# A constant operand of TensorE is moved in SBUF: the negated identity lies behind the g tiles, at their remainder modulo 512 bytes

**Profile.** One profiled execution on the slowest core, in us unless ns is written; L12 is line 12 of the kernel. 1 busy time (PEld: TensorE's weight loads), 2 busy tenths in 40 slices (PEclk: granted clock), 3 DMA queues, 4 the chain that ended last, 5 costly groups with the idle time before them and its releaser, 6 DMA issues.

```text
span 4359.9 us, 105701 instructions
## 1 busy us (share of the span) xinstructions
PE 4270.2 (98%) x36300; PEld 4196.3 (96%) x36300; DVE 4235.2 (97%) x8731; ACT 3730.0 (86%) x5698; POOL 3399.6 (78%) x2464
## 2 busy tenths in 40 slices
PE   7999997999999999999999999999999999999999
PEld 6889887999999999999999999999999999999999
DVE  7999997999999989999999999999999899999999
ACT  6999998888888898888888888888888988888887
POOL 1222217998888889988888889988888899888887
PEclk9999998999999999999999999999999999999999
DMA  2222222000000020000000010000000100000001
GB/s 63 82 82 84 80 75 87 0 0 0 0 0 0 0 77 0 0 0 0 0 0 0 14 63 0 0 0 0 0 0 0 39 0 0 0 0 0 0 0 39
DMA packets 87707, 85.54 MB, mean 20 GB/s; under 512 B 4721, under 2 KB 87537, under 8 KB 87665
## 3 DMA queue, kind: packets, MB, share of 16 engines
q1 hardware_dynamic: 87664, 85.08, 6.2%
HBM read 51.51 MB, written 33.55 MB: 20 GB/s over the span
## 4 chain that ended last, share of the span: by engine, by line
PE 95%; ACT 3%; issue 1%; DVE 1%; DMA 0%; SPq 0%; POOL 0%; ACTq 0%; DVEq 0%; POOLq 0%
PE ps L482 60%; PE ps L501 19%; PE ps L429 5%; PE ps L464 3%; PE ps L515 2%; PE ps L406 2%; PE ps L417 2%; ACT state L593 1%; ACT g_hi L607 1%; PE ps L441 1%; PE ps L453 1%; ACT state L612 0%; ACT g_lo L619 0%; DVE x_sb L706 0%; ACT th L630 0%
## 5 line engine op out<-in xcount | busy, mean ns | idle before, releaser
L357 POOL TENSOR_TENSOR state<-state,th 128x1024 f32<-128x1024 f32 x960 | 2291.8, 2410 | 58.6 <-ACT th L630 58.6
L482 PE MATMUL ps<-w_hi,g_hi 128*128 128x256 f32 x7680 | 2228.6, 290 | 0.0
L482 PE MATMUL ps<-w_lo,g_hi 128*128 128x256 f32 x7680 | 2145.5, 279 | 0.0
L482 PE MATMUL ps<-w_hi,g_lo 128*128 128x256 f32 x7680 | 2143.4, 279 | 0.0
L812 DVE SCALAR_TENSOR_TENSOR state<-ps,rstd,c_bc 128x256 f32<-128x256 f32 x3712 | 1539.5, 477 | 36.0 <-PE ps L482 19.3
L482 PEld LDWEIGHTS ps<-w_hi,g_lo 128*128 128x128 f32 x7680 | 1452.9, 189 | 0.0
L607 ACT ACTIVATE g_hi<-ps 128x1024 fp32r<-128x1024 f32 x960 | 987.7, 1029 | 541.9 <-PE ps L501 541.9
L482 PEld LDWEIGHTS ps<-w_hi,g_hi 128*128 128x128 f32 x7680 | 1448.6, 189 | 0.0
L482 PEld LDWEIGHTS ps<-w_lo,g_hi 128*128 128x128 f32 x7680 | 1446.8, 188 | 0.0
L802 DVE BATCH_NORM_STATS2 st<-state 128x6 f32<-128x512 f32 x1920 | 1271.2, 704 | 15.2 <-ACT state L612 15.2
L501 PE MATMUL ps<-ident,state 128*128 128x128 f32 x7680 | 997.3, 273 | 24.1 <-ACT state L612 24.1
(11 more groups left out here) (80 smaller groups left out, 2537.0 us busy)
## 6 DMA issues: line engine op xcount, KB each, us to landing
xin<-in_x SPq DMA_DIRECT2D x64, 256.0 KB, 2.7
xres<-in_x SPq DMA_DIRECT2D x64, 256.0 KB, 2.7
x_scratch<-xres SPq DMA_DIRECT2D x64, 256.0 KB, 2.2
x_sb<-x_scratch SPq DMA_DIRECT2D x32, 512.0 KB, 8.7
out<-x_sb SPq DMA_DIRECT2D x32, 512.0 KB, 3.0
gw<-in_L_gnn_W SPq DMA_DIRECT2D x1, 256.0 KB, 2.7
a_bc<-in_L_gnn_a SPq DMA_DIRECT2D x1, 256.0 KB, 4.3
adj_i<-in_adj SPq DMA_DIRECT2D x1, 256.0 KB, 4.5
```

The costliest lines, as they stand in the source:

```text
L357: nc.gpsimd.tensor_tensor(state[:, j], state[:, j], th[:, j % TR], ALU.add).then_inc(f_u, 1)
L482: last = nc.tensor.matmul(ps[:, q + t // 2, t % 2 * C:(t % 2 + 1) * C], g[:, r, t, c], w[:, c], start=(c == 0 and n == 0), stop=(c == CB - ...
```

**Old kernel.**

| | before |
|---|---|
| median of 3 runs | 4361.22 us (4360.77 to 4362.36) |
| profiled execution | 4361.73 us, span 4359.9 us |
| TensorE products busy | 4270.2 us, 98% |
| TensorE weight loads busy | 4196.3 us, 96% |
| VectorE busy | 4235.2 us, 97% |
| ScalarE busy | 3730.0 us, 86% |
| GpSimd busy | 3399.6 us, 78% |
| mean granted TensorE clock | 0.993 |

**Computes.**

```python
def _L0_ffn_ref(x, ln_w, ln_b, W, b):
    def step(h, _):
        h = h + 0.01 * jnp.tanh(h)
        h = h * jax.nn.sigmoid(h)
        h = _layernorm(h, ln_w, ln_b)
        h = jnp.einsum('bsc,dc->bsd', h, W) + b     # C = 256
        return (h, None)
    x, _ = jax.lax.scan(step, x, None, length=30)
    return x

# x: (64, 256, 256) float32
x = x + _L0_gnn_ref(_layernorm(x), adj, gnn_W, gnn_a)   # graph attention, once
x = x + _L0_ffn_ref(_layernorm(x), ln_w, ln_b, W, b)    # 30 steps for each row
```

**Modification.** The tile `neg_ident` (128 partitions of 512 bytes) is allocated behind `g_lo`, and an unused tile of the same size takes its old place, so every tile from `avg` to `g_lo` stays where it was. `g_hi` and `g_lo` are 16,384 bytes a partition each, and each g block of 128 columns is 512 bytes, so `neg_ident` comes to the same remainder modulo 512 as all of them. The three tiles behind it (`x_shift`, `c_less_1`, `rstd_g`) move up by 512 bytes. No instruction is added, dropped or moved.

```diff
         ident = sb("ident", [P, P])
-        neg_ident = sb("neg_ident", [P, P], F32R)
+        spare_id = sb("spare_id", [P, P])
         avg = sb("avg", [P, P])
...
         g_hi = sb("g_hi", [P, GR, UT, CB, P], F32R)
         g_lo = sb("g_lo", [P, GR, UT, CB, P], F32R)
+        neg_ident = sb("neg_ident", [P, P], F32R)
         x_shift = sb("x_shift", [P, HALVES])
```

**Forecast.** TensorE was taken to bound the kernel where the change acts. The sum was 4361.2 us plus nothing, give or take run spread and slightly different engine interleaving: 4361 us predicted, range 4356 to 4366 us.

**After the run.** Run time went down by 0.63%.

The kernel after took 4333.99 us (median of four runs, 4332.61 to 4335.24) against 4361.35 us before: a ratio of 0.9937, with a 95% interval of 0.9925 to 0.9949. It is 27 us, or 0.63%, faster. The profiled execution took 4332.91 us with a span of 4331.1 us, 28.8 us less than the span before.

The account below looks back on a forecast made before the run.

Parts of the forecast that it names:

- What bounds the kernel: TensorE, whose products and transposes the chain never leaves, slot after slot, in the stretch shown.
- the subtracting product itself has nothing to give back: One product in each of 960 slots, 0.11 to 0.12 us, advances at its neighbours' pace; no gain expected.
- bounded it there at 5 us: Most the subtracting product could give back at the chain's 0.01 us resolution: 960 times 0.005 us, about 5 us.
- The row that told it: Chain rows: 15 products ahead of the subtracting product take 1.72 and 1.77 us; the unevenness was not put down to the address.
- The way to slower that was named: Identity's load or product collides with the read of `g_hi`, doubling 0.115 us: about 4472 us; slower by over 0.2%: 0.07.

**Why the prediction was wrong.**

It forecast no change, 4361 us within 4356 to 4366 us, and gave faster by over 0.2% a chance of 0.07. The kernel took 4333.99 us in place of 4361.35 us.

**What bounds the kernel was right.** TensorE's stream of products does, slot after slot, and the gain is all in it: its busy time fell by 29.2 us and the span by 28.8 us.

**That the subtracting product itself has nothing to give back was right too.** It takes 0.11 to 0.12 us of the chain before and 0.12 us after. The step from there to "the change has nothing to give" is the one that failed. The forecast looked for the price of the address at the instruction that reads the address, and bounded it there at 5 us. The price, 27.4 us by the medians, lies in the 24 products around it, which read nothing that moved.

**The row that told it was read and put aside.** The forecast saw 15 products in 1.72 us and in 1.77 us from slot to slot, noted that this "changes side from slot to slot while the address of the identity does not", and so cleared the address. But a cause that is the same in every slot can well make a result that changes from slot to slot, if what it does is flip a state. The stream of loads and products can go at two paces that both hold themselves, about 113 and 118 ns from one product to the next. Before, the pace flipped at 939 of 958 subtracting products; between them it held, over the transposes too. After, it flipped at 8 of 958 and stayed at the fast pace. Half of the slots were 0.08 us longer (3.82 against 3.74 us) and now nearly all are 3.75 us. That is 30 ns on average, 27.8 us over the 931 slots that hold no wait.

**The main cause** is the remainder of the negated identity's address modulo 128 bytes: it was 0, as that of the weight tiles that stream through TensorE while it is loaded, and is now 64, as that of the g tiles. With the identity at its new high place but back at 0 modulo 128 the kernel took 4361.5 us, at two such addresses. With it low in SBUF at 64 modulo 128, and the end tiles unmoved, it took 4332.9 us. Equality modulo 512 isn't needed: 64 modulo 512 gave 4333.4 us. Place, shifted tiles and mere chance are out.

**Why 64 is good here is shown only in part.** For the 24 products the runs decide: what costs is that the stationary g tiles and the moving w tiles have the same remainder modulo 128. With g tiles, w tiles and identity all at 0 the kernel took 4412.5 us, and with all at 64 4401.1 us; with g tiles and identity at 0 and the w tiles at 64 it took 4328.6 us. That the load of the identity is hindered by the same rule, while `w_hi` streams, is argued and not shown. In every fast kernel the identity has both another remainder than the w tiles and the same as the g tiles. The identity at a third remainder, or unlike g and w tiles that are equal, would be the test, and neither was run. Nor do the runs show that a number of hindered loads makes the flip: the other load beside the subtracting product, that of the next g tile while `g_hi` streams, has the remainder of `g_hi` in every kernel, fast or slow. What is shown is that with the g and w tiles apart the pace flips at the subtracting product where the identity is with the w tiles, also when it is loaded twice in a slot, and holds where it is with the g tiles. Why one such product flips a pace, no run here shows.

**The way to slower that was named** was that the identity at the g tiles' remainder would collide with `g_hi`, its own moving operand, and bring the time to about 4472 us. Nothing like that came. Something small is there. Timeline after, starts of products:

```profile
2011.03 0.28 PE L516 MATMUL ps<-g_hi,neg_ident 128*128 128x256 f32 x1
2011.15 0.28 PE L483 MATMUL ps<-w_hi,g_hi 128*128 128x256 f32 x1
2011.27 0.29 PE L483 MATMUL ps<-w_lo,g_hi 128*128 128x256 f32 x1
2011.39 0.28 PE L483 MATMUL ps<-w_hi,g_lo 128*128 128x256 f32 x1
2011.51 0.28 PE L483 MATMUL ps<-w_hi,g_hi 128*128 128x256 f32 x1
2011.62 0.28 PE L483 MATMUL ps<-w_lo,g_hi 128*128 128x256 f32 x1
2011.74 0.28 PE L483 MATMUL ps<-w_hi,g_lo 128*128 128x256 f32 x1
```

Four steps of 0.12 us from the subtracting product on, and then the steps are back at 0.11 to 0.12 us; a slot is 3.75 us where the fast slots of before were 3.74 us. Over the whole trace the medians of these four steps are 119, 118, 124 and 118 ns, and they are the same with g tiles and identity at 0 and w tiles at 64. What makes them wasn't tried.

The Trainium skill, "TensorE: Matmul & The Clock Gate", section "Back-to-back issue gap", says that in a stream of loads and products the spacing is set by both. These traces agree: the 24 products change pace, 113 against 118 ns, with nothing changed but the addresses of tiles. The Trainium skill, "TensorE: Matmul & The Clock Gate", section "LDWEIGHTS (loading the stationary operand)", gives columns / 1.2 ns, an estimate of 107 ns for 128 columns. The formula for a lone product in the Trainium skill, "TensorE: Matmul & The Clock Gate", section "Back-to-back issue gap", gives an estimate of 109 ns for 256 columns. By these two estimates neither leaves the other much slack here. Measured, a load lasts 188 ns from its start to its end, and one load and one product start every 113 or 118 ns.

**What to carry to other kernels.**

Where TensorE is the limit and each product has a load of its own that hides behind the product ahead, lay out SBUF so that the stationary tiles, the small constant ones included, have one remainder modulo 128 bytes and the moving ones the other (one at 0, the other at 64). From the worst layout to the best that was 4412.5 - 4328.6 = 84 us here, 1.9%. This was seen with moving tiles of 256 columns; the transposes, with 128, showed nothing of it. When the same group of instructions takes two lengths in turn, ask what flips it before calling it noise, and look for the cause where the pace changes, not at the instruction that is slow. A tile moved for any other reason shifts what lies behind it; compare the remainders before reading anything else into the time.

**What the runs showed of the hardware that I had not expected.**

- A load of the stationary operand and the stream of the moving one hinder each other or not by their addresses. With g and w tiles at equal remainders modulo 128 the 15 products took 1.77 to 1.78 us; with different ones, and the identity at that of the g tiles, 1.71 to 1.72 us. The Trainium skill, "TensorE: Matmul & The Clock Gate", part "What happens when you issue a matmul", says that TensorE reads SBUF by two independent ports, one for each. The measurement decides: here the address of one changed the pace of both. By what, and whether other distances than multiples of 64 bytes matter, wasn't tried.
- The stream has memory. At one and the same layout it ran at 113 or 118 ns a product for 24 products on end, through eight transposes, and the address of the stationary tile of one product in 33 decided which.
- The durations of the loads don't show any of this: the loads of the identity and of the 24 products have a median of 188 ns in the kernel before and after. The products' durations show it faintly, with a median of 281 ns before and 276 ns after for those with `g_hi`. The distance from start to start is what adds up to the time.
